# Two attentions inside a long one-core kernel: order of transposes, of a layer norm, and constant matmuls

## The diff under test

Three things are done. In the attention's loop on TensorE the transposes of a bank come before the value products of the bank ahead of it. In attention(1) VectorE does the layer norm and its transposed copy first and spreads keys and values after. Constant matmuls are added after every `x_transposes` (16 after the first, 5 after the others), before each bank's value products (5), before the first transposes of attention(1) (6), before and after the transposes of the attention output (5 and 6) and in retention (54 instead of 36); those before the transposed norm of attention(1) go from 26 to 4. They write banks 6, 1, 3 and 2.

```diff
                     ins.then_inc(av_sb[a], 1)
 
-                if a == 1:
-                    make_k()
-                    make_v()
                 layernorm(1 if a == 0 else 3)
                 xT_copy(1 if a == 0 else 3)
-                if a == 0:
-                    make_k()
-                    make_v()
+                make_k()
+                make_v()
...
             def x_transposes(i):
                 if i:
-                    keep_clock(LN_WARM)
+                    keep_clock(4 if i == 3 else LN_WARM)
                 pe.wait_ge(xn_ready, i + 1)
...
                 ins.then_inc(xT_ps, 1)
+                keep_clock(5 if i else 16)
...
                 for i in range(n + 3):
                     if i < n:
+                        if i >= 3:
+                            pe.wait_ge(asub[a], i - 2)
                         if i == 2:
                             pe.wait_ge(av_sb[a], 1)
-                        if i >= 3:
-                            pe.wait_ge(asub[a], i - 2)
...
+                    if 2 <= i <= n + 1:
+                        m = i - 2
+                        if a == 1 and m == 0:
+                            keep_clock(6, 1)
+                        pe.wait_ge(aexp[a], m + 1)
+                        if m >= 2:
+                            pe.wait_ge(at2_sb[a], m - 1)
+                        for j in range(4):
+                            ins = pe.transpose(ps[:, 5 + m % 2, j * P:(j + 1) * P],
+                                               att_prob[a][:, m, 2 * j:2 * j + 2, :].rearrange("p h t -> p (h t)"), ident)
+                        ins.then_inc(at2_ps[a], 1)
                     if i >= 3:
                         m = i - 3
+                        keep_clock(5, 1)
+                        if m == 0:
+                            pe.wait_ge(av_sb[a], 1)
                         pe.wait_ge(at2_sb[a], m + 1)
...
                         ins.then_inc(ao_ps[a], 1)
-                    if 2 <= i <= n + 1:
-                        m = i - 2
-                        pe.wait_ge(aexp[a], m + 1)
-                        if m >= 2:
-                            pe.wait_ge(at2_sb[a], m - 1)
-                        for j in range(4):
-                            ins = pe.transpose(ps[:, 5 + m % 2, j * P:(j + 1) * P],
-                                               att_prob[a][:, m, 2 * j:2 * j + 2, :].rearrange("p h t -> p (h t)"), ident)
-                        ins.then_inc(at2_ps[a], 1)
+                keep_clock(5, 3)
                 pe.wait_ge(ao_sb[a], n)
...
                 ins.then_inc(aoT_ps[a], 1)
+                keep_clock(6, 3)
                 pe.wait_ge(aoT_sb[a], 1)
...
-            keep_clock(36, 2)
+            keep_clock(54, 2)
             pe.wait_ge(ret_o_done, 1)
```

## What the kernel has to compute

```python
x = x + _L0_xattn_ref(_layernorm(x), ctx_512, ...)
x = x + _L0_attn_ref(_layernorm(x), wq, wk, wv, wo)      # the kernel's attention(0)
x = x + _L0_ffn_ref(_layernorm(x), ...)                  # 32 experts
x = x + _L1_xattn_ref(_layernorm(x), ctx_512, Wq, Wkv_expand, Wout)   # attention(1)
x = x + _L1_attn_ref(_layernorm(x), ...)                 # retention
x = x + _L1_ffn_ref(_layernorm(x), ...)
...
# attention(1): keys and values come from the latent, not from x
qp = q @ Wq.T
kv = latent_kv @ Wkv_expand.T
attn = softmax(where(causal, qh @ kh.T * inv_sqrt_d, min))
out = (attn @ vh).reshape(b, sq, H) @ Wout.T
```

## Baseline

| what | before |
|---|---|
| median device time, us | 419.57 |
| time of the profiled execution, us | 415.88 |
| its span, us | 413.8 |
| mean granted TensorE clock | 0.975 |
| busy: TensorE matmul | 377.2 us (91%) |
| busy: VectorE | 152.2 us (37%) |
| busy: ScalarE | 85.2 us (21%) |
| constant matmuls (L961) | 210, 26.1 us |
| TensorE in the chain that ended last | 78% |
| VectorE in it | 12% |

### Profiler output for the unedited kernel

The page is one execution under the profiler, slowest core; times in us unless marked ns, Lnnn a source line. Parts: engine busy times, 40 slices in busy tenths (PEclk is TensorE's granted clock), DMA queues, the critical chain, the costliest instruction groups (busy, mean ns, idle before and its releaser), DMA issues.

```text
span 413.8 us, 5052 instructions
## 1 busy us (share of the span) xinstructions
PE 377.2 (91%) x2078; PEld 235.8 (57%) x2080; DVE 152.2 (37%) x326; ACT 85.2 (21%) x163; POOL 23.4 (6%) x45
## 2 busy tenths in 40 slices
PE   8879899999889997889999999999777799689997
PEld 6769577876686564456545444443355446454456
DVE  2272355477431244234122222213253343734221
ACT  1011243443730014002212221221002015101011
POOL 1040000000000100011000000000100100000220
PEclk9999999999999998699999999999989999899999
DMA  8999799400006000060998898999499100000000
GB/s 305 388 418 446 289 427 425 190 2 0 2 2 228 0 2 0 10 245 10 340 363 339 322 333 349 324 378 433 178 424 423 50 0 2 0 2 0 0 0 27
DMA packets 7591, 79.41 MB, mean 192 GB/s; under 512 B 977, under 2 KB 1745, under 8 KB 2513
## 3 DMA queue, kind: packets, MB, share of 16 engines
q1 hardware_dynamic: 7568, 79.09, 48.4%
HBM read 78.82 MB, written 0.26 MB: 191 GB/s over the span
## 4 chain that ended last, share of the span: by engine, by line
PE 78%; DVE 12%; issue 3%; DMA 2%; ACT 2%; POOL 2%; SPq 0%; DVEq 0%; ACTq 0%; POOLq 0%
PE ps L1272 9%; PE ps L1400 8%; PE ps L1078 6%; PE ps L1059 4%; PE ps L1299 4%; PE ps L1297 3%; PE ps L1344 3%; PE ps L1117 3%; PE ps L1259 3%; PE ps L1304 3%; PE ps L1069 3%; PE ps L991 3%; PE ps L1232 3%; DMA rd<-in_wkr 2%; PE ps L1215 2%
## 5 line engine op out<-in xcount | busy, mean ns | idle before, releaser
L1272 PE MATMUL ps<-rd,ra 128*64 128x384 f32 x224 | 39.2, 492 | 0.0
L1078 PE MATMUL ps<-rd,ra 128*128 128x128 f32 x256 | 31.4, 276 | 0.0
L1078 PEld LDWEIGHTS ps<-rd,ra 128*128 128x128 f32 x256 | 29.9, 192 | 2.3 <-issue 2.0
L1059 PE MATMUL ps<-rd 128*128 128x512 f32 x64 | 30.1, 594 | 0.7 <-DVE rd L643 0.7
L1272 PEld LDWEIGHTS ps<-rd,ra 128*64 128x64 f32 x224 | 14.8, 136 | 25.6 <-issue 25.6
L1400 PE MATMUL ps<-rd,xnT 128*128 128x512 f32 x64 | 28.0, 593 | 0.0
L961 PE MATMUL ps<-ones 128*128 128x256 bf16 x210 | 26.1, 286 | 1.0 <-POOL ones L368 1.0
L961 PEld LDWEIGHTS ps<-ones 128*128 128x128 bf16 x210 | 21.4, 103 | 7.8 <-issue 3.5
L439 ACT ACTIVATE ra<-ps,sv 128x1024 f32<-128x1024 f32 x16 | 17.8, 1115 | 38.0 <-DVE sv L666 37.9
L835 DVE COPY xnT<-ps 128x512 f32<-128x512 f32 x14 | 9.7, 691 | 39.5 <-PE ps L1299 39.5
L666 DVE TENSOR_REDUCE sv<-ps 128x1 f32<-128x1024 f32 x16 | 19.6, 1223 | 8.6 <-PE ps L1059 8.6
(11 more groups left out here) (231 smaller groups left out, 513.2 us busy)
## 6 DMA issues: line engine op xcount, KB each, us to landing
rd<-in_ring SPq DMA_DIRECT2D x16, 2304.0 KB, 9.0
rd<-in_f1gu SPq DMA_DIRECT2D x8, 1024.0 KB, 12.7
rb<-in_wb SPq DMA_DIRECT2D x1, 5120.0 KB, 35.4
ra<-in_e SPq DMA_DIRECT2D x2, 2560.0 KB, 9.4
rb<-in_b SPq DMA_DIRECT2D x1, 5120.0 KB, 20.8
ra<-in_wr SPq DMA_DIRECT2D x4, 1152.0 KB, 15.9
ra<-in_wq SPq DMA_DIRECT2D x4, 1024.0 KB, 20.0
ra<-in_f1s SPq DMA_DIRECT2D x1, 2048.0 KB, 28.4
```

The costliest lines, as they stand in the source:

```text
L1059: ins = pe.matmul(ps[:, 2 * (u % 2) + half, :], rows, kvT[:, u % 2, half * 512:half * 512 + 512], start=True, stop=True)
L1078: ins = pe.matmul(ps[:, 6, 0:P], probT_x[u % 2][:, j, :], kvr[:, u % 2, j, :], start=(j == 0), stop=(j == J - 1))
L1272: ins = pe.matmul(ps[CAP * e:CAP * e + CAP, 2 + p % 2, 0:2 * I0].rearrange("p (g n) -> p g n", g=2), moe_xq[q % 2][:, c, CAP * e4:CAP * e4 ...
```

## A guess before measuring

TensorE bounds it almost everywhere, but where the change acts, short VectorE and ScalarE chains and the low clock after them do. Terms of 6.2, 3.7 and 2.0 sum to 11.9 us, less 0.8: 408.5 us expected, range 404.5 to 412.5.

## Measured

The edit saved 3.9% of the run time.

The changed kernel takes 402.71 us as the median of ten executions (401.49 to 405.44), the kernel before, beside it, 419.81 us (417.51 to 424.21). The ratio is 0.9608 with a 95% interval of 0.9569 to 0.9647: 17.1 us less. The medians are over all executions, while the ratios and their intervals leave out those executions of the kernel before that lie more than 1.5% above its fastest, so that a ratio can give a somewhat smaller gain than two medians. The profiled execution took 401.81 us with a span of 399.7 us.

What follows compares the result with a forecast made beforehand.

Steps and rivals of the forecast that it cites:

- the second attention: Second attention: norm first and query products at a higher clock were counted to save 6.2 us together.
- retention: Retention: 18 more constant matmuls (2.1 us) fit in a 2.8 us wait; projection falls from 5.40 to about 3.5: 2.0 us.
- the norm: Start of the second attention: with the layer norm first, TensorE transposes at 302.4 instead of 307.05 us, saving 4.7 us.
- the first attention: First attention: earlier last value products, output transposes and a faster projection save 3.7 us together.
- an allowance for joints: Whole kernel: 0.8 us taken off the 11.9 us sum for joints that fit worse.
- the queries: Second attention: the 32 query products, 5.46 us against 3.74 in the first attention, save 1.7 us.
- The last value products: First attention: by chaining full-clock durations they end at 164.4 instead of 166.0 us.
- The output transposes: First attention: they save 0.4 us.
- the projection: First attention: the projection falls from 5.52 to 3.70 us.
- they fall into waits: Constant matmuls outside the places counted: they fall into waits; no size was given.
- the second attention's loop: Second attention's loop: five constant matmuls a step eat what the order gives.

## Looking back

### Why the prediction was right in direction and too small

Predicted were 408.5 us, in a range of 404.5 to 412.5, from a sum of 11.9 us; measured were 402.71, 17.1 us less than before. The direction was right, and the three places where the time was to come from, the second attention, the first and retention, gave gains. The size was too small by 5.8 us. Of these, 2.8 are the distance between the traced execution and the median, which the prediction kept, 1.6 the norm, 0.8 the first attention and 0.8 an allowance for joints; the queries and retention gave 0.1 and 0.3 less than their terms, and 0.2 come from the terms of the second attention, 4.7 and 1.7, which make 6.4 where 6.2 were counted.

- **The main cause.** The largest single part is the norm of the second attention, first on VectorE. With it put late again the kernel took 409.5 us instead of 402.7, 6.8 us more, and the stage 29.21 us instead of 22.57. The order of work alone (norm first and transposes ahead, no added constants) gave 13.0 us of the 17.1; the constants alone gave 8.6. They overlap by about 4.5 us, since both take away low-clock time, the first attention's above all: that stage falls from 32.97 us to 27.43 with the order alone, to 29.48 with the constants alone, and to 28.49 with both.
- **The norm term was given as 4.7 us and measured 6.3.** The prediction let TensorE become free only after key and value products at the low clock that the trace before showed there:

```profile
298.32 1.88 PE L1144 MATMUL ps<-ctx64T,ra 128*128 128x128 f32 x8 [0.88 <-DVE x L605]
300.00 1.92 PE L1147 MATMUL ps<-ra,ctx64T 128*128 128x512 f32 x2
...
307.05 0.75 PE L969 MATMUL ps<-cst,xn 128*128 128x128 f32 x4 [2.24 <-DVE xn L596]
```

In the changed kernel they took 1.13 and 1.02 us, 1.65 less, so the transposes came 3.31 us after the residual add instead of 9.57. The clock at these two products varies: in a second trace of the kernel before it was full, and in the kernel with the new order and no added constants it was low again (1.64 and 1.92 us), the transposes coming 4.78 us after the add, close to the 4.9 of the prediction. All five traces with the added constants have it full; that the constants do this isn't shown. The query products gave 1.6 us, against 1.7 predicted. Together the stage fell by 7.9 us and not by 6.2.
- **The first attention was given as 3.7 us and measured 4.5.** The last value products end 22.58 us after the residual add instead of 24.86: 2.3 us instead of the 1.6 that the prediction had from chaining durations at full clock. The output transposes gave 0.4 and the projection 1.8 (5.52 to 3.70 us), as predicted.
- **Retention was given as 2.0 us and measured 1.7**, all of it its projection (5.40 to 3.70 us, where 3.5 was expected).
- **The step that failed most was the base.** The three terms, 14.1 us as measured, were read in an execution that took 415.88 us, and the prediction took them off the median of 419.57, as if the 3.7 us between the two would stay. Of constant matmuls outside the three places, as the 16 at the head, it said only that they fall into waits, and so gave them nothing. The distance shrank to 0.9 us. Of the executions of the kernel before, those at a mean granted clock of 0.975 or 0.979 took 415.7 to 416.8 us, at 0.971 they took 417.5 to 419.2 and at 0.967 they took 418.8 to 419.8. Half of the executions of the changed kernel have 1.00 (401.5 to 402.3 us), and the others 0.996 or 0.992 (403.1 to 405.4): it loses the clock less often, and less of it. So the 17.1 us are 14.1 between the profiled executions, plus 3.9 by which the median of before (419.81) lies over its profiled execution, minus 0.9 by which that of after does.
- **Where the median execution of before loses these 3.9 us isn't shown**, as both of its traces are of its quickest executions. The head is one candidate: with its 16 constants taken away, the changed kernel took 405.6 us, 2.9 more, and its clock stood at 0.58 and 0.57 from 14 to 18 us. But that trace puts 1.1 us at the head and 1.7 in retention, where nothing was changed. With all added constants away, the head alone lost 2.9 us in the one execution traced. Nor do the 16 constants always keep the clock there. Of the four kernels traced with them, only the changed kernel kept it, with a head of 141.1 us; in the other three the clock fell at 22 to 24 us instead, and the head took 141.6 to 141.9 us, against 142.3 in the trace without the 16.
- **The 0.8 us taken off for joints that fit worse** had no ground in the end: the three places together gave 14.1 us where 11.9 were counted, and only retention's term came out smaller by more than 0.1. What the prediction said of the second attention's loop, that constants eat there what the order gives, holds: without the query products themselves, the stretch from their start to the next residual add took 13.93 us before, 12.82 with the order alone and 13.88 with both. It holds in the first attention too, where with the order in place the constants cost 1.06 us in the loop. Both are read in one execution of the kernel with the order alone, whose clock stayed full in these two stretches.

By the Trainium skill, "TensorE: Matmul & The Clock Gate", section "What's actually happening", the window over which the chip judges TensorE's activity is free-running and isn't reset when a kernel starts, so that the moment at which the clock changes varies. The traces agree that it varies: the kernel before, traced twice, lost the full clock at about 162 us in one execution and after 164 us in the other, and next between 298 and 299 us in the one and between 178 and 182 us in the other. That this window is the reason no run here shows.

### What to carry to other kernels

VectorE works in the order in which its instructions are written, too: the norm started 6.99 us after the residual add with keys and values ahead of it, and 0.72 us after it without. Put ahead what starts the next chain, and behind it what is needed only later; that gave 6.8 us. Fill TensorE's waits with constant matmuls where nothing else can go, but count them as work where the chain has become tight: in a loop that was already dense they cost 1.06 us. When a profiled execution is quicker than the median, ask what its mean clock is beside the others', and widen the range by that difference, as the change may act on it too: here 3.7 us between the two before became 0.9 after. Trace a kernel more than once before a sum rests on where its clock fell.

### What the runs showed of the hardware

- Short waits were enough for the clock to fall. In the first attention of before TensorE was busy for 2.5 of the 4 us from 156 on, with no single wait above 1.0 us, and the clock was at 0.50 from 162 us to about 172.
- Whether it falls differs between executions of the same instructions. Retention's projection ran at full clock in four of the five traces with 54 constants ahead of it, and at low clock in the fifth, with the same instructions; with 36 constants it ran at low clock in all three traces.
- A low clock costs what TensorE has to do then: the projection of eight matmuls of 128x512 took 3.70 us at full clock and 5.40 to 6.04 us where most of it ran at low clock.
